# A fused language-model layer on one core: stage seams reordered, and the query stage of the linear attention rebuilt

**Trace summary.** The page is one execution under the profiler, slowest core; times in us unless marked ns, Lnnn a source line. Parts: engine busy times, 40 slices in busy tenths (PEclk is TensorE's granted clock), DMA queues, the critical chain, the costliest instruction groups (busy, mean ns, idle before and its releaser), DMA issues.

```text
span 1405.1 us, 25851 instructions
## 1 busy us (share of the span) xinstructions
PE 1361.3 (97%) x8554; PEld 1240.8 (88%) x8555; DVE 1067.4 (76%) x2022; ACT 738.4 (53%) x1393; POOL 469.2 (33%) x436
## 2 busy tenths in 40 slices
PE   6999999999999999999999799999999999999996
PEld 5999999999999999998888678888788889999996
DVE  5788888878878977988688776877656368878784
ACT  4655665575566656656432565777633323333332
POOL 6532242234223322343168303343405402222222
PEclk9999999999999999999999899999989999999998
DMA  7423113212311321210033322000072578777783
GB/s 218 150 90 108 67 48 124 92 47 94 121 47 64 110 87 47 100 66 27 23 138 110 128 68 87 30 22 30 1 322 97 191 268 256 255 251 247 243 250 95
DMA packets 46984, 169.27 MB, mean 120 GB/s; under 512 B 7089, under 2 KB 27185, under 8 KB 38353
## 3 DMA queue, kind: packets, MB, share of 16 engines
q1 hardware_dynamic: 30624, 117.27, 23.0%
q0 software_dynamic: 16304, 51.28, 12.8%
HBM read 118.96 MB, written 41.17 MB: 114 GB/s over the span
## 4 chain that ended last, share of the span: by engine, by line
PE 90%; DVE 3%; ACT 3%; issue 1%; DMA 1%; POOL 1%; POOLq 0%; DVEq 0%; ACTq 0%
PE bank L770 25%; PE bank L772 24%; PE bank L771 24%; PE bank L952 4%; PE bank L917 2%; PE bank L1072 2%; PE bank L742 1%; PE bank L764 1%; PE bank L923 1%; PE bank L943 1%; ACT hTr L1173 1%; PE bank L1019 1%; PE bank L708 1%; ACT hTh L1176 1%; PE bank L1091 1%
## 5 line engine op out<-in xcount | busy, mean ns | idle before, releaser
L1567 DVE TENSOR_TENSOR hTl<-hTr,hTh 128x512 fp32r<-128x512 f32 x192 | 203.8, 1085 | 64.5 <-ACT hTh L1176 64.4
L770 PE MATMUL bank<-w2h,hTh 128*128 128x256 f32 x768 | 221.4, 288 | 0.6 <-DVE hTl L1567 0.6
L549 POOL TENSOR_TENSOR ares<-an,rows_mem 128x1024 f32<-128x1024 f32 x24 | 85.1, 3545 | 396.4 <-DVE an L1535 396.4
L772 PE MATMUL bank<-w2h,hTl 128*128 128x256 f32 x768 | 217.1, 283 | 0.0
L771 PE MATMUL bank<-w2l,hTh 128*128 128x256 f32 x768 | 217.1, 283 | 0.0
L1173 ACT ACTIVATE hTr<-bank,colv 128x512 f32<-128x512 f32 x192 | 131.9, 687 | 123.1 <-PE bank L772 122.0
L770 PE MATMUL bank<-aTh,w1h 128*128 128x512 f32 x384 | 150.0, 391 | 1.1 <-DVE aTl L1567 1.1
L771 PE MATMUL bank<-aTl,w1h 128*128 128x512 f32 x384 | 149.7, 390 | 0.0
L772 PE MATMUL bank<-aTh,w1l 128*128 128x512 f32 x384 | 149.6, 389 | 0.0
L770 PEld LDWEIGHTS bank<-w2h,hTh 128*128 128x128 f32 x768 | 147.0, 191 | 1.0 <-DVE hTl L1567 0.8
L771 PEld LDWEIGHTS bank<-w2l,hTh 128*128 128x128 f32 x768 | 147.2, 192 | 0.1
(11 more groups left out here) (290 smaller groups left out, 3706.7 us busy)
## 6 DMA issues: line engine op xcount, KB each, us to landing
lo<-wg_lo SPq DMA_DIRECT2D x38, 1408.0 KB, 5.7
px<-in_wgu POOLq DMA_DIRECT2D x22, 448.0 KB, 4.8
wg_hi<-ph POOLq DMA_DIRECT2D x22, 448.0 KB, 2.9
wg_lo<-pl POOLq DMA_DIRECT2D x22, 448.0 KB, 4.3
wgh<-wg_hi SPq DMA_DIRECT2D x7, 1408.0 KB, 15.7
w1r<-in_w1T SPq DMA_DIRECT2D x6, 1024.0 KB, 4.8
w2r<-in_w2T SPq DMA_DIRECT2D x6, 1024.0 KB, 4.9
slots_x<-zero POOLq DMA_DIRECT2D x40, 130.0 KB, 4.8
```

The lines of the kernel that those rows point to most:

```text
L549: pool.tensor_tensor(ares[b][:], an[b][:], ln1row[:, 0, ds(l * D, D)].unsqueeze(1).to_broadcast([P, GT, D]), ALU.mult)\
L770: pe.matmul(dst, wh, xh, start=first, stop=False, skip_group_check=shared)
L772: return pe.matmul(dst, wl, xh, start=False, stop=last, skip_group_check=shared)
L1567: dve.tensor_tensor(part, whole, high_part, ALU.subtract).then_inc(ok, 1)
```

**Timings so far.**

| what | value |
|---|---|
| time, median of 3 | 1403.74 us (1402.4 to 1406.21) |
| profiled execution, its own time | 1406.67 us |
| its span | 1405.1 us |
| busy, PE | 1361.3 us (97%) |
| busy, DVE | 1067.4 us (76%) |
| busy, ACT | 738.4 us (53%) |
| busy, POOL | 469.2 us (33%) |
| granted TensorE clock, mean | 0.985 of full |

**Reference program.**

```python
h = tok(x)                                   # embedding, 6 blocks of (linear mix, layernorm, ReLU MLP, layernorm), 2048 x 256
h = h + attn(layernorm(h)); h = h + ffn(layernorm(h))
# attn: 16 heads of 64, random features of 64
def softmax_kernel(data, P, is_query):
    dd = einsum('bhnd,md->bhnm', dn * data, P)
    diag = (sum(data * data, -1) * 0.5 * dn * dn)[..., None]
    mx = max(dd, -1, keepdims=True) if is_query else max(dd)      # keys: one maximum over everything
    return ratio * (exp(dd - diag - mx) + EPS)
qp, kp = softmax_kernel(q, P, True), softmax_kernel(k, P, False)
D_inv = 1.0 / einsum('bhnm,bhm->bhn', qp, kp.sum(-2))
out = einsum('bhme,bhnm,bhn->bhne', einsum('bhnm,bhne->bhme', kp, v), qp, D_inv)
return out.reshape(b, n, H * DH) @ Wo + bo
# ffn: a shared gated expert plus the best 2 of 7 routed experts, hidden width 704
```

**Change tried.**

- The attended product takes the features and `cmat` as float32r high and low parts, in three matmuls. ScalarE writes the high parts, VectorE the new low ones (`turned_low`, `cml`).
- For three of every four query steps ScalarE squares each head by itself and adds the squares up in its accumulator output; VectorE's sum stays for the first of four.
- The standard deviations of the layernorm of pairs 0 to 2, 3 to 5, and 6 and 7 are taken by one root each; it was one for each pair. Loops are unrolled for it.
- The maximum of the keys over partitions: a transpose and a broadcasting matmul of TensorE with a VectorE reduction between, in place of GpSimd's reduction over partitions. VectorE's sum of the last key squares stands behind it.
- The first pair of keys reads the normed tokens in place, not by way of loaded copies. The first group's evacuation at the start of the program is shared by ScalarE and VectorE. At the handover to the shared expert the turns, logits and the last attended product change order; at the handover to the routed experts the first load of low weights no longer waits for the last shared gate.

```diff
@@ -369,7 +371,7 @@
         wp_bank = [bank[0], bank[1], bank[4], bank[5], bank[6], bank[7], bank[6], bank[7]]
         def token_bank(p):
-            return bank[7 if p == 7 else p % 2]
+            return bank[{6: 4, 7: 7}.get(p, p % 2)]
         def normed_bank(i):
             return bank[(2 if i < 2 else 4) + i % 2]
...
@@ -430,10 +431,9 @@
                     if step == 0:
                         sp.wait_ge(ares_ok, NL * NG)
                         sp.wait_ge(z_done, NL * NG * 2)
-                        sp.wait_ge(ta2_ok, 1)
                     else:
                         sp.wait_ge(used, per * (NT - 1 + b))
-                    hnT_load(b, b)
+                        hnT_load(b, b)
                 if step == 1:
                     sp.dma_start(wq[:], d["wqkv"][:, 0]).then_inc(wq_in, 16)
...
@@ -494,10 +495,10 @@
             sp.dma_start(wdn[:, LATE[0]:LATE[1]], d["wdn"][:, LATE[0]:LATE[1]]).then_inc(wdn_in, 16)
             out_init(2)
             sp.wait_ge(slots_ok, 2)
+            sp.wait_ge(init_in, 16 * (NG - 1))
+            low_load(0, 0)
             sp.wait_ge(sgu_done, FIC * NG)
-            low_load(0, 0)
             sp.dma_start(wdn[:, LATE[1]:LATE[2]], d["wdn"][:, LATE[1]:LATE[2]]).then_inc(wdn_in, 16)
-            sp.wait_ge(init_in, 16 * (NG - 1))
             low_load(1, 1)
             for b in range(2):
                 sp.wait_ge(tu_done, b + 1)
...
@@ -635,8 +636,6 @@
                 if t in (GT - 1, 2 * GT - 1, NT - 1):
                     add_bias(t // GT if t < NT - 1 else 2)
-            pool.wait_ge(mx_step, 2)
-            pool.partition_all_reduce(mxa[:], mx1[:], P, RMAX).then_inc(mxa_ok, 1)
             pool.wait_ge(ctx_done, 3)
             pool.memset(ctxT[:], 0.0).then_inc(kset, 1)
...
@@ -864,28 +864,38 @@
             for i in (2, 3):
                 turn_normed(i)
-            def project(b, dst, w, hf, done):
+            def project(tokens, dst, w, hf, done):
                 wh, wl = (x[:, :, hf * HALF:(hf + 1) * HALF] for x in w)
                 for kc in range(KD):
-                    mm = split_product(bank[dst][:], ((hnTh[b][:, kc, :], hnTl[b][:, kc, :]), (wh[:, kc, :], wl[:, kc, :])),
-                                       kc == 0, kc == KD - 1)
+                    mm = split_product(bank[dst][:], (tokens(kc), (wh[:, kc, :], wl[:, kc, :])), kc == 0, kc == KD - 1)
                 mm.then_inc(done, 1)
+            def loaded(b):
+                return lambda kc: (hnTh[b][:, kc, :], hnTl[b][:, kc, :])
+
+            def in_place(t):
+                return lambda kc: tuple(x[:, t * D + kc * P:t * D + (kc + 1) * P] for x in (hnh, hnl))
+
             pe.wait_ge(wkql_ok, 1)
-            pe.wait_ge(wpkl_ok, 1)
             pe.wait_ge(ta2_evac, 2)
+            pe.wait_ge(ta2_ok, 1)
             def key_pair(i):
                 for b in range(2):
-                    pe.wait_ge(hnT_in[b], i * 32 + 32)
+                    first = isinstance(i, int) and i == 0
+                    if not first:
+                        pe.wait_ge(hnT_in[b], i * 32)
+                    tokens = in_place(b) if first else loaded(b)
                     for hf in range(2):
                         w = i * 4 + (2 * b + hf)
                         pe.wait_ge(sq_ok, w + 1)
-                        project(b, 2 * hf, (wkh, wkl), hf, k_done)
+                        project(tokens, 2 * hf, (wkh, wkl), hf, k_done)
+                        if first and b == 0 and hf == 0:
+                            pe.wait_ge(wpkl_ok, 1)
                         pe.wait_ge(ddk_ok, w + 1)
-                        project(b, 2 * hf + 1, (wpkh, wpkl), hf, kd_done)
+                        project(tokens, 2 * hf + 1, (wpkh, wpkl), hf, kd_done)
             key_pair(0)
             with_features(4)
...
@@ -905,6 +915,16 @@
             pe.sem_inc(ctx_done, 2)
             pe.sem_inc(tq_done, 2)
+            def maximum_over_partitions():
+
+                pe.wait_ge(mx_step, 2)
+                pe.wait_ge(sq_ok, 2 * NT + 1)
+                pe.wait_ge(kset, 4)
+                pe.transpose(bank[0][0:1, 0:P], mx1[:], ident[:]).then_inc(mxa_ok, 1)
+                pe.wait_ge(mx_step, 3)
+                pe.matmul(bank[0][:, P:P + 1], onesk[0:1, :], mxa[0:1, :], start=True, stop=True).then_inc(mxa_ok, 1)
+
+            maximum_over_partitions()
             pe.wait_ge(ta2_evac, 2 * NG)
             pe.wait_ge(wp_evac, 8)
             for t in range(NT):
...
@@ -946,11 +966,13 @@
             def attended(i, j):
                 b, hf = j // 2 % 2, j % 2
                 pe.wait_ge(qT_ok, i * 4 + (j + 1))
+                pe.wait_ge(ql_ok, i * 4 + (j + 1))
                 if hf == 0:
                     pe.wait_ge(h2_ok, i * 2 + (j // 2 + 1))
                 for p in range(4):
-                    mm = pe.matmul(bank[6 + b][:, 0:D], qT[hf][:, p, :], cmat[:, hf * 4 + p, :],
-                                   start=(hf == 0 and p == 0), stop=(hf == 1 and p == 3))
+                    mm = split_product(bank[6 + b][:, 0:D], ((qTh[hf][:, p, :], qTl[hf][:, p, :]),
+                                                             (cmh[:, hf * 4 + p, :], cml[:, hf * 4 + p, :])),
+                                       hf == 0 and p == 0, hf == 1 and p == 3)
                 if hf == 1:
                     mm.then_inc(o_done, 1)
...
@@ -992,6 +1014,7 @@
                     query(0, j)
                 if j == 2:
                     pe.wait_ge(c_ok, 4)
+                    pe.wait_ge(kc2_ok, 6)
                 if j == 3:
                     attended(0, 0)
                 if j >= 2:
...
@@ -1096,32 +1119,36 @@
                 return pe.value_load(uei[0:1, ds(i * 2 + j, 1)], min_val=0, max_val=NE - 1) * GW
             last = NT // 2 - 1
+            pe.wait_ge(qsq_ok, 2 * NT + 1)
+            turn_r(0)
             attended(last, 1)
             pe.wait_ge(qe_ok, 2 * NT - 1)
-            for p in (0, 1):
-                turn_r(p)
+            turn_r(1)
             turn_features(last, 2)
             for p in (2, 3):
                 turn_r(p)
             attended(last, 2)
             turn_features(last, 3)
-            for p in (4, 5, 6):
+            for p in (4, 5):
                 turn_r(p)
+            attended(last, 3)
             pe.wait_ge(h2_ok, NT + 1)
-            for p in (0, 1, 2, 3):
-                logits(p)
-            attended(last, 3)
-            for p in (4, 5, 6):
+            for p in (0, 1, 2):
                 logits(p)
             pe.wait_ge(sh_ok, 32)
             pe.wait_ge(qe_ok, 2 * NT)
+            pe.wait_ge(rT_ok, 6)
             shared_gate(0)
+            turn_r(6)
             turn_r(7)
+            for p in (3, 4):
+                logits(p)
             shared_gate(1)
             pe.wait_ge(aw_in, 96)
-            logits(7)
+            for p in (5, 6, 7):
+                logits(p)
             for n in range(2, FIC * NG):
                 shared_gate(n)
                 if n == 6:
...
@@ -1264,10 +1292,15 @@
             embedded_turned(0)
             root(ln1_step, 0, 0, std1)
             embedded_turned(1)
+            act.wait_ge(vec_in, 16)
+            act.wait_ge(ta_done, 1)
+            for c in range(KD):
+                if c == 1:
+                    act.wait_ge(at_evac, 2)
+                act.activation(aTh[:, c, :], bank[4 + c][:], ACT.Identity, scale=colv[:, FC + c:FC + c + 1],
+                               bias=colv[:, FC + KD + c:FC + KD + c + 1]).then_inc(at_evac, 1)
             act.wait_ge(w2_in, 16)
             act.activation(w2h[:].rearrange("p a n -> p (a n)"), w2r[:].rearrange("p a n -> p (a n)"), ACT.Copy).then_inc(w2h_ok, 1)
-            act.wait_ge(vec_in, 16)
-            turned_a(0, 0, 0, 0, 4)
             for u in range(NG):
                 group(0, u, True, False)
             with act.Fori(1, NL - 1) as l:
...
@@ -1331,10 +1364,17 @@
             def q_square(i, j):
                 act.wait_ge(q_done, i * 4 + (j + 1))
-                act.activation(qsq[j % 2][:], bank[2 * (j % 2)][:], ACT.Square, scale=0.25).then_inc(qsq_ok, 1)
-
-
-            act.wait_ge(mx_step, 3)
+                if j == 0:
+                    act.activation(qsq[0][:], bank[0][:], ACT.Square, scale=0.25).then_inc(qsq_ok, 1)
+                else:
+                    for h1 in range(HH):
+                        hs = slice(h1 * DH, (h1 + 1) * DH)
+                        ins = act.activation(qsq[j % 2][:, hs], bank[2 * (j % 2)][:, hs], ACT.Square, scale=0.25,
+                                             accum_out=qs[j % 2][:, 1, h1:h1 + 1])
+                    ins.then_inc(qsq_ok, 1)
+
+
+            act.wait_ge(mx_step, 4)
             for t in range(NT):
                 halves = [slice(0, HALF), slice(HALF, HD)] if t == 0 else [slice(0, HD)]
                 for n, at in enumerate(halves):
...
@@ -1356,18 +1396,19 @@
             q_exp(0, 0)
             for k in range(4):
                 act.wait_ge(c_done, k + 1)
```

(184 more changed lines are left out.)

14 lines of the change are left out of this document (6 added, 8 removed).

**Forecast.** The prediction took TensorE to bound the query stage. Its terms, 9 (attended product) + 5 (keys' maximum) + 2 (shared handover) + 2 (routed handover and start) - 1 (cmat), took 17 us off 1403.7: 1387 us, range 1376 to 1399.

**Effect.** New time over old: 1.0065, so slower.

| | before | after |
|---|---|---|
| time, median | 1404.18 us (1402.4 to 1406.97, 6 runs) | 1412.49 us (1411.75 to 1418.28, 6 runs) |
| ratio | | 1.0065, interval 1.0045 to 1.0085 |
| span of the profiled execution | 1405.1 us | 1410.7 us |

What follows compares the result with a forecast made beforehand.

Steps and rivals of the forecast that it cites:

- TensorE bounds the query stage, so its list decides: Query stage: float32r attended product saves 0.4 us in each of 32 steps, about 12 us, of which 9 counted.
- VectorE gives up three sums and takes four subtractions, near even: Query stage: VectorE's load stays about the same, as needed to keep up with a pair of some 18.3 us.
- The way to the other side that I named: Query stage: 0.3 us extra per accumulated square, ScalarE sets the pace, 1416 us; chance of slower 0.06.
- Keys' maximum: TensorE's 8.1 us wait at the keys' maximum: 3 us off by a shorter chain, 2 us by the clock.
- Handover to the shared expert: Between query stage and shared expert, at a clock of 0.53: new order keeps TensorE fuller, 2 us saved.
- Start and handover to the routed experts: Program start and the step into the routed experts: 1 to 2 us saved together.
- Low parts of cmat: Before the first attended product: computing the new low parts costs about 1 us.
- the seams: Outside the query stage's steps: keys' maximum 5 us, handover to the shared expert 2, routed handover and start 2.

**Why the prediction was wrong.**

I forecast 1387 us (1376 to 1399); it was 1412.5 us, on the other side.

- **"TensorE bounds the query stage, so its list decides" (forecast: 9 us saved).** The step that failed. The saving on TensorE is real, if a little smaller than said: the twelve float32r matmuls of an attended step start 0.12 us apart and take about 1.6 us against 1.89 us, and an undisturbed step is 4.61 us against 4.92 us, 10 us in 32 steps and not 12. But I went from "VectorE gives up three sums and takes four subtractions, near even" to "it keeps up". That compares busy times. The new subtraction stands first in VectorE's list and needs ScalarE's copy of what TensorE has just turned, which VectorE itself wrote last. The list goes in order, so VectorE idles until the copy is there, 1.38 us in the steps shown and 39.0 us over 25 steps, and TensorE then waits for VectorE, 23.4 us in all, mostly in the steps in which VectorE also has the residual and its statistics. The stage grew from 160.4 to 179.0 us.
- **The main cause of the slower kernel** is that wait. With only the subtraction moved behind the maxima of the same step, all operations kept, the stage fell to 164.0 us and the kernel took 1403.3 us; with the product back in float32 it was 164.5 us and 1401.4 us. No other run took more off the changed kernel by undoing or moving one thing.
- **The way to the other side that I named (the accumulator makes ScalarE the pace, 1416 us).** It did not come, and that the measured time lies near its 1416 us is chance: the stage did grow by about the 20 us named, but by VectorE's wait. A square with its read takes 0.2 us, eight 1.58 us, and not 0.5 us each. With the squares whole again the kernel got slower still, 1422.9 us, because VectorE had the sums back in its round. The squares do cost something beside a full TensorE: with the float32 product back, the stage was 164.5 us with them and 160.4 us without. That is lost at the two large roots, where ScalarE has two table loads of 1.28 us and eight squares in one step, and in one step at the start of the pairs, whose cause stays open. That table loads went from every pair to three roots gave nothing: with product and squares as before the stage was 160.4 us, as in the kernel before.
- **Keys' maximum (forecast: 3 us from the shorter chain and 2 us from the clock).** The sum is right, its two terms are not. From the last key projection to the first context product it is 4.3 us against 8.5 us, so the chain gave 4.2 us; the context behind it, where the granted clock was 0.64 from 790 to 800 us before and 0.83 from 780 to 790 us after, is only 0.9 us shorter.
- **Handover to the shared expert (forecast: 2 us saved).** Too small. The stretch up to the first shared product is 7.3 us shorter, but about 4 us of turns and logits moved behind that product, and up to the shared expert's last product 4.5 us are won. Before, the granted clock was 0.79 of full from 1010 to 1020 us and 0.53, near the 1.2 GHz level, from 1020 to 1030 us, and the last attended product's eight records took 3.76 us in place of 1.89 us; after, it is 1.00 in both stretches, and 0.88 only from 1030 to 1040 us. How much of this the new order gives every time is not shown: with the same order there the clock was 1.00 from 1010 to 1030 us in one run and 0.83 in two others.
- **Start and handover to the routed experts (forecast: 1 to 2 us saved together).** In the profiled runs it was 5.7 us won and 4.1 us lost, 1.6 us together: in the range by luck. Of the start, 4.5 us come from the step between the last product of the blocks and the first key product, 5.6 us before and 1.2 us in each of the seven kernels with the changed seams; the rest moves by 6.7 us between those kernels. The handover got longer because the change took away the wait for the last shared gate, but put the first load into the buffer that lies on the residual, and so behind the store of the output. That store landed at 1129.2 us, behind 3.7 MB of weights, and the load went out 6.4 us behind the last shared gate's last product, where it was 1.4 us before. With the old buffers and order the handover was 1.9 us in place of 6.4 us.
- **Low parts of cmat (forecast: 1 us lost).** They cost nothing that shows. The first attended product comes 20.8 us after the first query product, with them and also with the product back in float32 and the low parts gone.

The seams and roots alone, with product and squares as before, give 1398.0 us, 0.55% or about 8 us off the kernel before (4 to 11 us by its interval), near the 9 us that I had put on the seams together (5 + 2 + 2). By the ratios to the kernel before, the new product and squares together cost (1.0065 - 0.9945) x 1404 = 17 us, near the 18.6 us of the stage in the traces.

**What to carry to other kernels.**

When work moves from one engine to another, follow the new operation's input back: if it comes from the engine's own last output by way of two others, its place in the engine's list matters more than its length, and something that does not depend on it must stand in front. Equal busy time is no answer; add up one round of the loop, for the fullest step and not the mean one. And before dropping a wait for an early load, ask which other wait its buffer brings: here the store of the residual in place of the last shared gate.

**What the runs showed of the hardware.**

- **VectorE and GpSimd hold each other up, and a small shift at the start decides which.** In the changed kernel's profiled run the fixed rows are worked on by GpSimd from 29.44 us, in the run with product and squares as before from 30.82 us, since their load landed later. The timeline of the changed kernel at 42 us:

```profile
42.21 2.49 DVE L1618 TENSOR_TENSOR hTl<-hTr,hTh 128x512 fp32r<-128x512 f32 x4
...
42.48 5.59 POOL L550 TENSOR_TENSOR ares<-an,rows_mem 128x1024 f32<-128x1024 f32 x1 [1.13 <-DVE an L1586]
```

and of the other run:

```profile
41.13 8.25 DVE L1608 TENSOR_TENSOR hTl<-hTr,hTh 128x512 fp32r<-128x512 f32 x4
...
43.10 2.35 POOL L550 TENSOR_TENSOR ares<-an,rows_mem 128x1024 f32<-128x1024 f32 x1
```

The four subtractions take 2.49 us with GpSimd's sum at 5.59 us, or 8.25 us with GpSimd's at 2.35 us. The windows of the changed kernel and then of the other run:

```profile
40.00:50.00 10.00, 8.52 (x72) 8.32 (x71) 5.90 (x12) 4.79 (x8) 8.69 (x5) 1.00 0.80 317
```

```profile
40.00:50.00 10.00, 4.59 (x27) 3.89 (x26) 10.00 (x8) 1.54 (x3) 9.63 (x9) 0.83 0.87 317
```

In the second case TensorE was busy only for 4.59 of the 10 us, against 8.52, and the clock was 0.83, from 50 to 60 us too; the last product of the blocks came 6.5 us later (689.69 against 683.15 us), and most of that lies here. The Trainium skill, page "SBUF — State Buffer", says in its section "SBUF: two separate sides" that a VectorE operation with two SBUF inputs and a GpSimd operation that reads SBUF exclude each other for a whole instruction. The trace agrees: in each run one of the two is stretched, to 5.59 us from 2.35 us or to 8.25 us from 2.49 us. That this also sorts the times of single runs into upper and lower ones (1389.65 to 1402.22 us for one kernel) is argued, not shown.
- **The granted clock in the same place differs between kernels with the same work there.** Two kernels that differ only in loads issued over 80 us later (and in how the start went, by the first point) had 1.00 and 0.83 from 1010 to 1030 us, and the stage there took 102.7 and 105.6 us. Before a difference of that size between two traces is put down to an edit, the clock of both has to be compared.
- **An accumulator output costs little in a row of small activations.** The read has a record of its own of 0.19 to 0.25 us, but it overlaps: squares of 64 columns with a read start 0.2 us apart, as the exponentials without one do (eight in 1.75 us).
